# Splitting half of the two-tile pairs in rounded parts, with products six steps ahead, in a recommendation tower on one core

## What was changed

Two lines of the planning code, outside the engines' programs, are changed. The second one makes the list of split pairs longer: from step 866 (`END[BT - 3]`) on, pairs with an even number and two active tiles are split too, which makes 288 split pairs instead of 265. The first one bounds the lead of the products from step 331 on by `NH - 1` = 6, the number of buffers of `crossH` less one, where it was 10 with two tiles and 16 with one. A lead of 7 to 9 comes about where several steps are made as one bunch. The start of the last tile's dot products moves by one loop.

```diff
@@ -225,7 +225,7 @@
     free_ = [FULL_FREE[p] + 2 for p in bunch_ if FULL_FREE[p] is not None]
 
     come_ = [j - AHEAD_IN for j in JOIN if 0 < j <= bunch_[0]]
-    at_ = max([bunch_[0] - AHEAD[len(active(bunch_[0]))], ISSUE[-1] if ISSUE else -LA] + free_ + come_)
+    at_ = max([bunch_[0] - min(AHEAD[len(active(bunch_[0]))], NH - 1 if bunch_[0] >= FROM else LA), ISSUE[-1] if ISSUE else -LA] + free_ + come_)
     ISSUE += [at_] * len(bunch_)
     MADE_AT.setdefault(at_, []).extend(bunch_)
 
@@ -234,7 +234,7 @@
 PAIR_END = [min(b + 1, b // KT * KT + KT - 1) for b in PAIR_BEGIN]
 
 SPLIT_PAIRS = [q for q, b in enumerate(PAIR_BEGIN)
-               if b >= FROM and len(active(b)) == len(active(PAIR_END[q])) >= NS - 1]
+               if b >= FROM and len(active(b)) == len(active(PAIR_END[q])) >= (NS - 1 if b < END[BT - 3] or q % 2 else NS - 2)]
 SPLIT_STEP = [False] * NSTEP
 for q_ in SPLIT_PAIRS:
     SPLIT_STEP[PAIR_BEGIN[q_]:PAIR_END[q_] + 1] = [True] * (PAIR_END[q_] + 1 - PAIR_BEGIN[q_])
```

## The program it belongs to

```python
# B = 1024 samples, E = U = 300, K = 200
h = jnp.concatenate([q1, q2], axis=1) @ w5 + b5      # q1, q2: attention pooling of the embeddings
f6 = h @ w6 + b6
iu, ju = jnp.triu_indices(E, k=1)
g = (v @ v.T)[iu, ju]
cross = h[:, iu] * h[:, ju] * g
f7 = cross @ w7 + b7
out8 = jnp.concatenate([f6, f7], axis=1) @ w8 + b8
z = jnp.einsum('bu,bku->bk', out8, label_embedding)  # label_embedding: 1024 x 200 x 300
# then a three-layer perceptron on [z, dense_ctx]
```

## The kernel as it stood

| | before |
|---|---|
| median of 3 runs | 1947.3 us (1946.55 to 1951.13) |
| the profiled execution's own time | 1951.67 us |
| its span | 1949.8 us |
| TensorE matmul busy | 1748.4 us, 90% |
| VectorE busy | 1637.5 us, 84% |
| ScalarE busy | 925.4 us, 47% |
| GpSimd busy | 1265.2 us, 65% |
| mean granted TensorE clock | 0.958 of full |
| read from memory | 478.16 MB |

### Its profile

The page is one execution under the profiler, slowest core; times in us unless marked ns, Lnnn a source line. Parts: engine busy times, 40 slices in busy tenths (PEclk is TensorE's granted clock), DMA queues, the critical chain, the costliest instruction groups (busy, mean ns, idle before and its releaser), DMA issues.

```text
span 1949.8 us, 34825 instructions
## 1 busy us (share of the span) xinstructions
PE 1748.4 (90%) x10320; PEld 1465.5 (75%) x10320; DVE 1637.5 (84%) x6277; ACT 925.4 (47%) x2490; POOL 1265.2 (65%) x1111
## 2 busy tenths in 40 slices
PE   0487899899999999999999999999999999997762
PEld 0264566566666699999999999999999998665551
DVE  5568788787887348995599879979999999999897
ACT  3446657655675355555555555555555552000120
POOL 6755576665764188899799989998989993000000
PEclk9788899999999999999999999999999999999875
DMA  6666677675655248994389849877988889999996
GB/s 184 175 215 216 198 225 197 184 210 157 187 166 153 66 129 280 306 310 150 93 293 305 293 139 311 305 235 261 303 278 261 278 267 327 402 384 403 401 394 248
DMA packets 156088, 482.01 MB, mean 247 GB/s; under 512 B 22276, under 2 KB 34528, under 8 KB 155771
## 3 DMA queue, kind: packets, MB, share of 16 engines
q1 hardware_dynamic: 124392, 412.20, 61.5%
q0 software_dynamic: 19200, 61.47, 11.3%
q10 hardware_dynamic: 12306, 6.12, 1.1%
HBM read 478.16 MB, written 1.54 MB: 246 GB/s over the span
## 4 chain that ended last, share of the span: by engine, by line
PE 70%; DVE 14%; issue 6%; ACT 4%; DMA 4%; POOL 3%; SPq 0%; ACTq 0%; DVEq 0%
PE ps L1305 23%; PE ps L1316 17%; PE ps L1309 12%; PE ps L1284 8%; DVE le L807 6%; DVE full L786 3%; PE ps L1145 3%; POOL x L640 2%; DMA w<-in_w 2%; DVE junkv L680 2%; PE ps L1178 2%; PE ps L1246 2%; PE ps L1266 1%; DMA le<-in_le 1%; ACT pm L923 1%
## 5 line engine op out<-in xcount | busy, mean ns | idle before, releaser
L650 POOL TENSOR_TENSOR crossL<-full,crossH 128x512 fp32r<-128x512 f32 (+1 forms) x528 | 643.6, 1236 | 146.7 <-ACT crossH L1047 140.7
L807 DVE SCALAR_TENSOR_TENSOR le<-le,ps 128x300 f32<-128x300 f32 x1600 | 654.0, 464 | 3.7 <-DMA le<-in_le 3.7
L786 DVE SCALAR_TENSOR_TENSOR full<-ps,gate,wins 128x512 f32<-128x512 f32 (+3 forms) x924 | 497.9, 562 | 180.8 <-PE ps L1284 178.9
L1316 PE MATMUL ps<-w,full 128*128 128x300 f32 x1896 | 559.2, 430 | 20.9 <-DMA w<-in_w 20.6
L1305 PE MATMUL ps<-w7H,crossH 128*128 128x300 f32 x1892 | 538.1, 302 | 0.5 <-DVE w7L L795 0.5
L1305 PE MATMUL ps<-w7L,crossH 128*128 128x300 f32 x1892 | 533.8, 300 | 0.0
L1047 ACT ACTIVATE crossH<-full 128x512 fp32r<-128x512 f32 (+1 forms) x528 | 310.3, 588 | 420.2 <-DVE full L786 345.5
L640 POOL DMA_INDIRECT x<-in_table,idx x400 | 393.3, 983 | 121.4 <-issue 115.5
L1316 PEld LDWEIGHTS ps<-w,full 128*128 128x128 f32 x1896 | 349.1, 195 | 126.7 <-DMA w<-in_w 31.5
L1305 PEld LDWEIGHTS ps<-w7L,crossH 128*128 128x128 f32 x1892 | 356.6, 188 | 13.2
L1305 PEld LDWEIGHTS ps<-w7H,crossH 128*128 128x128 f32 x1892 | 356.0, 188 | 6.1 <-DVE w7L L795 3.0
(11 more groups left out here) (99 smaller groups left out, 977.5 us busy)
## 6 DMA issues: line engine op xcount, KB each, us to landing
le<-in_le SPq DMA_DIRECT2D x320, 750.0 KB, 4.9
w<-in_w SPq DMA_DIRECT2D x521, 300.0 KB, 4.8
x<-in_table,idx POOLq DMA_INDIRECT x400, 3.6
wins<-rows_out ACTq DMA_DIRECT2D x7, 640.0 KB, 4.5
stage<-in_pick SPq DMA_DIRECT2D x1, 1502.0 KB, 6.4
w<-in_w SPq DMA_DIRECT2D x2, 703.1 KB
rows_out<-qT ACTq DMA_DIRECT2D x7, 150.0 KB
h<-in_vi SPq DMA_DIRECT2D x1, 710.0 KB, 5.1
```

Of the source, the lines that this page charges most:

```text
L650: nc.gpsimd.tensor_tensor(crossL[:, p % NH, 0:n], full[:, ring(p, 0, len(active(p)))], crossH[:, p % NH, 0:n].bitcast(f32), ALU.subtract). ...
L786: last = nc.vector.scalar_tensor_tensor(full[:, ring(p, n, w)].rearrange("p (t b) -> p t b", b=P), ps[:, ABANK + BUNCH_OF[p] % 2, shared(p ...
L807: last = nc.vector.scalar_tensor_tensor(le[:, c % ZR, k % ZK, :], le[:, c % ZR, k % ZK, :], 1.0, ps[:, OUT_BANK[t], 0:EMB], ALU.mult, ALU. ...
L1316: last = nc.tensor.matmul(ps[:, ACC + SLOT[t], 0:EMB], full[:, ring(s, n, 1)], w7[:, m % WS, k, :], start=(s == JOIN[t]), stop=(s == END[t ...
```

## On the chip

New time over old: 1.0031, so close to no change.

The changed kernel takes 1955.52 us in the median of 7 runs (1950.46 to 1956.49). The kernel before, run beside it, takes 1949.56 us (1945.85 to 1953.83). The ratio is 1.0031 with a 95% interval of 1.0018 to 1.0044, so the change costs 3.5 to 8.6 us, about 6 us.

What follows compares the result with a forecast made beforehand. VectorE was taken to pace the two-tile stage. 1947.3 us plus 12.7 for eleven low weights less 3.7 given back made 1956.3 us; the prediction was 1956 us, 8 in 10 between 1947 and 1966.

Steps and rivals of the forecast that it cites:

- Direction and pacer: Two-tile stage: VectorE, busy without a gap from 1650 to 1750 us, sets the pace; kernel slower, chance 0.63.
- The price of a subtraction: Two-tile stage: 11 low weights on VectorE at 1.15 us each add 12.7 us where it has no idle time.
- The time given back: From 1750 to 1850 us: transfers that got ahead take back a third or so of 12.7 us, 3 to 4 us.
- TensorE's saving of 9 us: 23 split pairs, each 1.7 us of TensorE records instead of 2.1; 9 us saved, but off the pacer.
- The shorter lead: Lead of the products cut to six steps: put at nothing, as TensorE can't pass the second bunch's product earlier anyway.
- The strongest way to the other side: TensorE paces more two-tile pairs; half its 9 us gained, low weights absorbed in waits: 1943 us; faster overall given 0.13.

## Review

### Why the prediction was right, and which of its terms were not

The main cause of the measured outcome: the change gives VectorE eleven more subtractions (low weights) in the stage with two batch tiles, where VectorE has no idle time. That stage grew from 117.2 to 124.0 us. Eleven such subtractions added to the kernel before, with no reader and nothing else changed, took it to 124.9 us and the kernel to 1.0044 of its time (1.0031 to 1.0058). The changed kernel with these subtractions moved to GpSimd had the stage back at 116.9 us and the kernel at 0.9996 (0.9985 to 1.0008).

Direction and pacer: right. The prediction read VectorE as the pacer of the two-tile stage, because it was busy for all of 100 us and TensorE for 96, and said that the kernel would be slower. 1956 us was forecast and 1955.52 measured, a loss of about 9 us forecast against 6 measured (3.5 to 8.6). The lower granted clock of TensorE in that stage (0.97 of full from 1650 to 1750 us, 1.00 before) isn't the cause: with the eleven subtractions alone the clock was 1.00 and the loss was there.

The price of a subtraction: mis-sized. The prediction took the mean of the whole group, 1.15 us, and got 12.7 us for eleven. In the stage where they were added one lasts 0.80 us and holds up the next operation by 0.70 us, which makes 7.7 us; the stage itself grew by 6.8. The mean was made by the earlier stages, where all 107 subtractions of the kernel before lie. Most of them began while a subtraction of GpSimd was running, and lasted until 0.64 us after its end: 1.55 us in the median of the stretch from 1500 to 1550 us. In the stage with two tiles none began so. The step that failed was to price an operation by a mean over stages, when the change puts it into a stage in which it doesn't have to wait for its neighbour.

The time given back: also too large. The prediction let transfers get ahead during the longer stage and take 3.7 us off the idle time of VectorE in the one-tile stage. That stage went from 86.7 to 85.4 us, 1.3 us. With the subtractions alone it went to 87.0 us, nothing, and with 23 low weights on VectorE to 84.6 us, 2.1 us. The transfers ran slower in the longer stage (370 GB/s against 396) and at the old rate after it (399 against 398), so little was ahead. The 1.3 us may not come from there at all: with the subtractions moved to GpSimd, where the stage before was no longer than in the old kernel, the one-tile stage was 85.7 us, 1.0 us shorter too, and with the shorter lead alone it was 86.1. Differences of this size between single profiles aren't told from their spread, and why one kernel gives 1 to 2 us back and the other nothing wasn't settled.

The two errors had opposite signs: 12.7 us added and 3.7 given back were forecast, 6.8 and 1.3 came about. The forecast also started from 1947.3 us, the median of three runs, where the kernel before took 1949.56 us beside the changed one. That the total lies within a microsecond of the measured median is luck: the loss itself was forecast half as large again as it was.

TensorE's saving of 9 us being worth nothing: right. With the subtractions off VectorE, so that only TensorE's saving was left, its matmuls were busy for 101.3 us of the two-tile stage where it was 113.0, about 12 us less, and the kernel was neither faster nor slower. In that run VectorE was still busy for all 90 of 90 us and the transfers ran at 397 GB/s. Which of the two would stop a further gain first was not tried.

The shorter lead being worth nothing: right. With it alone the kernel took 0.9998 of the time before (0.9986 to 1.0011).

The strongest way to the other side, that TensorE paces more of the pairs than was read and half of its saving is gained, for 1943 us: it did not come about. Had it been so, the kernel with the subtractions on GpSimd would have been about 4.5 us faster than before. It was at most 2.9 us faster (0.9985 of the time before at the low end of the interval).

New waits of TensorE for the low weights, 19.2 us in ten stops, look like the cause and aren't. With the subtractions on GpSimd TensorE still waited 15.6 us for low weights, in 18 stops, and the loss was gone. The reading that fits both: TensorE has less to do than VectorE in this stage, so it has to wait somewhere, and a wait on its side costs nothing as long as it doesn't hold up VectorE.

### What to carry to other kernels

Before an engine is relieved, look whether the one that pays for it has idle time in that stage; here some 0.5 us a pair taken off TensorE in 23 pairs gained nothing, and 0.7 us in eleven of them, put on a VectorE without a gap, was paid in full. Price an added operation by the start of the next operation rather than by its duration, and by rows in which its neighbours do what they will do beside it, never by a mean over stages. Such rows were in the trace before: the same subtraction beside an idle GpSimd took 0.77 us, and eleven times 0.7 would have been near the truth. When spans of single executions differ by less than their spread, cut them at events that both programs have: here one execution had been 6.7 us luckier before the change began, and the stage times still showed a loss of 6.8 us that repeated within 1 us when it was made by other means.

### What the runs showed of the hardware

The same kind of VectorE subtraction with both inputs in SBUF (128x600, f32) took 0.77 us with GpSimd idle (0.764 to 0.774 in eleven), 0.80 us in the two-tile stage of the changed kernel, where GpSimd was busy 41 of 100 us, and 1.55 us in the median between 1500 and 1550 us, where GpSimd was busy 49 of 50 us with subtractions of its own. The Trainium skill, page "SBUF — State Buffer", section "Who interferes with whom", says that a VectorE instruction with two SBUF inputs contends with a GpSimd instruction that reads SBUF, because its second input comes through a read interface that the two share. The durations agree with that, and the traces show more: how busy GpSimd is isn't what decides, but which of the two begins first.

Two of VectorE's in the kernel before, each with the subtraction that GpSimd had running (start, duration, engine, line):

```profile
747.99 1.01 POOL L650 TENSOR_TENSOR crossL<-full,crossH 128x384 fp32r<-128x384 f32 x1
748.55 1.08 DVE L795 TENSOR_TENSOR w7L<-w,w7H 128x600 fp32r<-128x600 f32 x1
...
765.70 1.01 POOL L650 TENSOR_TENSOR crossL<-full,crossH 128x384 fp32r<-128x384 f32 x1
765.83 1.52 DVE L795 TENSOR_TENSOR w7L<-w,w7H 128x600 fp32r<-128x600 f32 x1
```

GpSimd's ends at 749.00 and at 766.71 us, VectorE's at 749.63 and at 767.35, both about 0.64 us later. It is so throughout: of the 107 in the kernel before, 90 began with 0.14 us or more of a GpSimd subtraction still to run, and each of the 90 ended 0.637 to 0.647 us after that one's end. The five that ran with GpSimd idle took 0.773 to 0.776 us.

The other way round it is GpSimd's that gets longer. With all low weights of the two-tile pairs on VectorE, GpSimd's first subtraction of a split pair began about 0.21 us after VectorE's:

```profile
1704.49 0.77 DVE L797 TENSOR_TENSOR w7L<-w,w7H 128x600 fp32r<-128x600 f32 x1
1704.71 1.15 POOL L652 TENSOR_TENSOR crossL<-full,crossH 128x256 fp32r<-128x256 f32 x1 [4.28 <-ACT crossH L1049]
```

VectorE's then took 0.765 to 0.771 us in the 21 that met a GpSimd subtraction so, no more than with GpSimd idle, and GpSimd's took 1.15 us in the median, against 0.74 where it began outside such a subtraction. In the changed kernel all eleven of the two-tile stage also began before GpSimd's, and took 0.77 to 0.82 us. The durations show that whichever of these two subtractions begins first holds up the other. That the shared interface is the reason, no run here shows.
